# Leaf weights of a routed two-layer network kept on chip, and found by a register

## The chip, the cores and the metric

One core of a Trainium2 chip runs the program. The metric is the device time of one execution in microseconds, and the median of several runs is what counts.

## The reference

The input is 64 images of 3 x 96 x 96. Patches of 16 x 16 become 36 tokens of 256 numbers, and a class token makes it 37 per image. One attention layer with 16 heads and no softmax is added to the tokens. Then follow a layer norm and an attention whose queries, keys and values come from three trees. A tree of depth 4 sends each token, by the signs of four inner products, to one of 16 leaves, and the leaf applies its own small network of two layers:

```
hidden = relu(x @ w1[leaf] + b1[leaf])     # 256 -> 64
y      = hidden @ w2[leaf] + b2[leaf]      # 64 -> 256
q, k, v = tree_q(x), tree_k(x), tree_v(x)
out = h + softmax(q @ k.T / sqrt(256)) @ v
```

## The kernel before

Three images make a tile of 112 rows (111 are tokens), and 22 tiles make six groups, five of four tiles and one of two. In the first 435 us, which the change leaves alone but for one small constant, the kernel embeds the tokens and does the first attention, group by group, and scores the nodes of the three trees.

Then the tokens of each tree are sorted by leaf. VectorE counts ranks and gives each token a slot, such that every block of 128 slots belongs to one leaf; a tree has 35 blocks, so there are 105. `leaf_row` is a row of 105 integers on chip, the leaf of each block, and `leaf_ready` says that a tree's part of it is there. POOL scatters the normalised tokens into the DRAM buffers `xs0` to `xs2`, one indirect transfer per tile and tree (`L503`, 66 of them).

The blocks then pass through a pipeline of steps; step s works on several blocks at once. SP loads chunks of five blocks (`load_tokens`, three buffers) and stores chunks of results to `ys0` to `ys2` (`store_tokens`, two buffers). For every block SP also loads a register with the block's leaf and fetches that leaf's pack, 128 x 388 numbers with both layers' weights and biases (`load_leaf`, eight buffers `w_sb`). On PE, step s is `turn_tokens(s)` (two transposes, L1273), `up(s - 1)` (L1283) and `down(s - 2)` (L1291). In `up` the weights are the stationary operand and the turned tokens the moving one, so the hidden block comes out with the 64 hidden units on the partitions, as `down` wants it; a 65th column makes the row of ones that carries the second bias. A matmul of float32 shows in the trace as two weight loads and two matmuls. VectorE copies the turned tokens out of PSUM (`tokens_copy`, L967). ScalarE does the relu (L637) and copies the results (`y_copy`, L645).

When all stores of a tree have landed (`stores_done`), POOL gathers its rows back into token order (`L507`, 22 transfers a tree), queries first, then keys, then values. From step 80 on the steps also carry the second attention: four steps a group (`late_step`), which turn queries (`turn_qk(g, 0)`) and keys (`turn_qk(g, 1)`, which waits for that group's gathered keys), multiply them (`attend`, L1315), and turn the probabilities (`turn_probs`). The product with the values (`weigh`, L1332) and the stores of the output come after the last block, as the values are gathered. The order on every engine is written out by hand, and waits name semaphores.

Of the kernel before, what the change touches and what calls it, by code (L numbers as in the profile page):

```python
# [12 lines left out]
GROUPS = -(-TILES // GT)  # L13
# [20 lines left out]
UP_COLS = LEAF_W + 1  # L34
PACK = KD * UP_COLS + 2 + D
# [23 lines left out]
CONSTS2 = 9  # L59
# [3 lines left out]
XS_BUFS, W_BUFS, XT_BUFS, H_BUFS, Y_BUFS = 3, 8, 3, 3, 2  # L63
AT_XN = 0
AT_Q = AT_XN + TILES * D
AT_K = AT_Q + TILES * D
AT_XS = AT_K + TILES * D
AT_W = AT_XS + XS_BUFS * CHUNK * D
AT_XT = AT_W + W_BUFS * PACK
AT_H = AT_XT + XT_BUFS * KD * B  # L70
# [7 lines left out]
assert AT_Q >= WT and AT_K <= WK + WSIZE and AT_XS >= WQ and AT_XS + XS_BUFS * CHUNK * D <= WO  # L78


def build_program(nc, x, weights, pos, tok, ident, cols, bo, bv, mask, mask_bias, steer, prefix, node_w, thr, iota, packs, out):
# [9 lines left out]
    with ExitStack() as ctx:  # L91
# [22 lines left out]
        w_sb = over("w", AT_W, [128, W_BUFS, PACK])  # L114
# [27 lines left out]
        iota_sb = sb("iota_sb", [1, BLOCKS])  # L142
        stats = sb("stats", [R, GT, 6])
# [39 lines left out]
        turned_ps, hid_ps, down_ps = banks[0:2], banks[2:4], banks[4:6]  # L183
# [60 lines left out]
        w_in = [sem(f"w_in{i}") for i in range(W_BUFS)]  # L244
        turned = sem("turned")
        xsT_ready = sem("xsT_ready")
        up_done = sem("up_done")
        hid_ready = sem("hid_ready")
# [94 lines left out]
        def _(sp):  # L343
# [28 lines left out]
            for dst, src in ((steer_sb[:, :], steer), (prefix_sb[:, :, :].rearrange("p a r -> p (a r)"), prefix),  # L372
                             (node_sb[:, :, :].rearrange("p k n -> p (k n)"), node_w),
                             (thr_sb[:, :, :].rearrange("p a n -> p (a n)"), thr), (iota_sb[:, :], iota)):
                sp.dma_start(dst, src[:, :]).then_inc(consts2, 16)
# [11 lines left out]
            def load_leaf(i):  # L387
                tree = i // BLOCKS
                if i >= W_BUFS:
                    sp.wait_ge(down_done, i - W_BUFS + 1)  # L390
                if i % BLOCKS == 0:
                    sp.wait_ge(leaf_ready, tree + 1)
                leaf = sp.value_load(leaf_row[0:1, i:i + 1], min_val=0, max_val=LEAVES - 1)
                sp.dma_start(w_sb[:, i % W_BUFS, :],
                             packs[bass.ds(leaf + LEAVES * tree, 1), :, :].rearrange("l p n -> p (l n)")
                             ).then_inc(w_in[i % W_BUFS], 16)
# [16 lines left out]

            sp.wait_ge(wo_done, PAIRS * GROUPS)
            for i in range(W_BUFS):
                load_leaf(i)
            for c in range(XS_BUFS):
                load_tokens(c)
            for i in range(NBLOCKS):
                if i + W_BUFS < NBLOCKS:  # L420
                    load_leaf(i + W_BUFS)
                if i % CHUNK == CHUNK - 1:
                    store_tokens(i // CHUNK)
                    if i // CHUNK + XS_BUFS < NCHUNKS:
                        load_tokens(i // CHUNK + XS_BUFS)
# [102 lines left out]
        def _(act):  # L528
# [103 lines left out]
            def relu(i):  # L632
                act.wait_ge(up_done, i + 1)
                if i >= H_BUFS:
                    act.wait_ge(down_done, i - H_BUFS + 1)
                bias = w_sb[0:UP_COLS, i % W_BUFS, KD * UP_COLS:KD * UP_COLS + 1]
                nc.scalar.activation(hid[0:UP_COLS, i % H_BUFS, :], hid_ps[i % 2][0:UP_COLS, 0:B], ACT.Relu,  # L637
                                     bias=bias).then_inc(hid_ready, 1)
# [29 lines left out]
            for s in range(NBLOCKS + 2):  # L668
                if 1 <= s <= NBLOCKS:
                    relu(s - 1)  # L670
                if s >= 2:
                    y_copy(s - 2)
# [10 lines left out]
        def _(dve):  # L683
# [278 lines left out]

            def tokens_copy(i):
# [33 lines left out]
            for s in range(NBLOCKS):  # L997
                tokens_copy(s)
# [22 lines left out]
        def _(pe):  # L1021
# [254 lines left out]

            def up(i):
                pe.wait_ge(xsT_ready, i + 1)
                pe.wait_ge(w_in[i % W_BUFS], 16 * (i // W_BUFS + 1))
                if i >= 2:  # L1280
                    pe.wait_ge(hid_ready, i - 1)
                for k in range(KD):
                    last = nc.tensor.matmul(hid_ps[i % 2][0:UP_COLS, 0:B], w_sb[:, i % W_BUFS, k * UP_COLS:(k + 1) * UP_COLS],  # L1283
                                            xsT[:, i % XT_BUFS, k, :], start=(k == 0), stop=(k == KD - 1))
                last.then_inc(up_done, 1)

            def down(i):
                pe.wait_ge(hid_ready, i + 1)
                if i >= 2:
                    pe.wait_ge(y_ready, i - 1)  # L1290
                nc.tensor.matmul(down_ps[i % 2][:, 0:D], hid[0:UP_COLS, i % H_BUFS, :], w_sb[0:UP_COLS, i % W_BUFS, PACK - D:PACK],  # L1291
# [46 lines left out]
            for s in range(NBLOCKS + 2):  # L1338
# [4 lines left out]
                if s >= 2:  # L1343
                    down(s - 2)
# [12 lines left out]
def launch_arrays(i):  # L1357
# [52 lines left out]
    packs = np.zeros((TREES, LEAVES, 128, PACK), f)  # L1410
    for t, c in enumerate(trees):
        w1 = i[f"L0_ffn_{c}_w1"].reshape(LEAVES, KD, 128, LEAF_W)
        for k in range(KD):
            packs[t, :, :, k * UP_COLS:k * UP_COLS + LEAF_W] = w1[:, k]
# [28 lines left out]
```

## Time and profile before

| | |
|---|---|
| median of 3 runs | 722.46 us (720.47 to 722.98) |
| the profiled execution | 723.69 us |
| its span, first to last instruction | 721.7 us |
| mean granted TensorE clock | 0.916 of 2.4 GHz |
| PE matmuls busy | 590.7 us, 82% of the span |
| VectorE, ScalarE, POOL busy | 353.8, 244.1 and 203.8 us |
| transfers | 94.37 MB, mean 131 GB/s |

Busy shares are averages over stages with different limits, so they don't say what a stage waits for. PE's busy time counts overlapping matmuls, whose ends are modelled. The time outside the span is the launch around the program. L1283 is line 1283 of the kernel before.

### The profile page before, as it was taken

How to read it: one execution, taken by the hardware profiler on the slowest of the kernel's cores; microseconds unless marked ns; L12 is line 12 of the kernel's file. 1: busy time of each engine (PE TensorE's matmuls, PEld its weight loads, DVE VectorE, ACT ScalarE, POOL GpSimd, SP SyncE). 2: the span in 40 equal slices, each digit the busy share in tenths (PEclk: the TensorE clock that was granted, in tenths of full speed). 3: DMA queues.
4: the chain of work that ended last, by engine and by line, in shares of the span. 5: the costliest groups of instructions: out<-in, count | busy, mean ns of one | idle time of the engine just before them, and what ended most of it. 6: DMA issues, size and time to landing. Idle time of an engine off the chain costs nothing.

```text
span 721.7 us, 12083 instructions
## 1 busy us (share of the span) xinstructions
PE 590.7 (82%) x4535; PEld 535.6 (74%) x4535; DVE 353.8 (49%) x765; ACT 244.1 (34%) x524; POOL 203.8 (28%) x171
## 2 busy tenths in 40 slices
PE   5699999999999999999999882038787787778553
PEld 5699999989999899989998871037676676668432
DVE  4683756475748574766575747012222222344222
ACT  5352333233423251334232320014344444445500
POOL 1140013021301130021029022777725602710073
PEclk9899999999999999999999995559998899899867
DMA  9799002000200010000000001569999999956254
GB/s 325 257 386 370 2 2 77 1 1 1 78 1 1 1 40 2 1 1 1 1 2 1 1 1 31 166 214 302 345 338 306 338 308 310 306 163 194 75 143 138
DMA packets 71148, 94.37 MB, mean 131 GB/s; under 512 B 5842, under 2 KB 62658, under 8 KB 71090
## 3 DMA queue, kind: packets, MB, share of 16 engines
q1 hardware_dynamic: 64754, 78.45, 33.3%
q0 software_dynamic: 6336, 15.15, 6.6%
q8 instruction: 37, 0.61, 0.4%
q14 instruction: 21, 0.17, 0.1%
HBM read 55.96 MB, written 37.62 MB: 130 GB/s over the span
## 4 chain that ended last, share of the span: by engine, by line
PE 72%; issue 7%; DVE 7%; POOL 6%; DMA 4%; ACT 3%; SPq 1%; POOLq 0%; DVEq 0%; ACTq 0%
PE bank L1074 14%; PE bank L1063 9%; PE bank L1115 8%; PE bank L1032 7%; PE bank L1283 7%; PE bank L1087 7%; PE bank L1291 6%; PE bank L1103 5%; PE bank L1273 3%; POOL xs L503 3%; POOL over_v_got L507 3%; PE bank L1144 1%; PE bank L1305 1%; PE bank L1315 1%; DMA ys<-over_y 1%
## 5 line engine op out<-in xcount | busy, mean ns | idle before, releaser
L1074 PE MATMUL bank<-sb_xT,sb_arena 128*128 128x448 f32 (+1 forms) x576 | 120.4, 356 | 3.2 <-DVE sb_v_sb L746 1.9
L558 ACT ACTIVATE sb_q_pad<-bank,sb_cols_sb 64x448 fp32r<-64x448 f32 (+1 forms) x96 | 57.5, 599 | 159.0 <-PE bank L1074 158.4
L967 DVE COPY over_xsT<-bank 128x256 f32<-128x256 f32 x105 | 44.6, 425 | 130.7 <-PE bank L1273 130.6
L1074 PEld LDWEIGHTS bank<-sb_xT,sb_arena 128*128 128x128 f32 x576 | 99.0, 189 | 12.4 <-issue 3.8
L1283 PE MATMUL bank<-over_xsT,over_w 128*65 128x128 f32 x420 | 71.6, 299 | 28.4 <-issue 26.2
L756 DVE SCALAR_TENSOR_TENSOR sb_q_pad<-bank,sb_cols_sb,sb_q_pad 64x448 fp32r<-64x448 f32 (+1 forms) x96 | 61.8, 644 | 65.2 <-ACT sb_q_pad L558 64.0
L1283 PEld LDWEIGHTS bank<-over_xsT,over_w 128*65 128x65 f32 x420 | 54.7, 153 | 31.6 <-issue 28.3
L1273 PE MATMUL bank<-sb_id_sb,over_xs 128*128 128x128 f32 x210 | 44.1, 295 | 38.1 <-DMA over_xs<-xs 38.1
L503 POOL DMA_INDIRECT xs<-over_xn_all,sb_x_raw x66 | 62.4, 945 | 40.8 <-DVE sb_x_raw L954 21.0
L1115 PE MATMUL bank<-sb_arena,sb_pairT 128*112 128x256 f32 x528 | 73.7, 288 | 0.0
L637 ACT ACTIVATE over_hid<-bank,over_w 65x128 f32<-65x128 f32 x105 | 37.9, 361 | 105.6 <-PE bank L1283 104.1
L1291 PE MATMUL bank<-over_w,over_hid 65*128 65x256 f32 x210 | 70.2, 419 | 0.0
L1115 PEld LDWEIGHTS bank<-sb_arena,sb_pairT 128*112 128x112 f32 x528 | 64.5, 175 | 6.1 <-issue 0.4
L1063 PE MATMUL bank<-sb_arena,sb_xT 128*112 128x256 f32 x528 | 67.8, 285 | 1.5 <-DVE sb_xT L739 1.4
L1273 PEld LDWEIGHTS bank<-sb_id_sb,over_xs 128*128 128x128 f32 x210 | 31.5, 156 | 48.5 <-DMA over_xs<-xs 38.2
L1063 PEld LDWEIGHTS bank<-sb_arena,sb_xT 128*112 128x112 f32 x528 | 64.6, 179 | 2.0 <-issue 1.7
L1087 PE MATMUL bank<-sb_q_pad,sb_k_high 128*112 128x224 f32 x352 | 58.3, 269 | 0.3 <-DVE sb_s_sb L774 0.3
L1032 PE MATMUL bank<-sb_arena 128*112 128x256 f32 x396 | 49.5, 288 | 8.9 <-DVE sb_arena L687 8.9
L1032 PEld LDWEIGHTS bank<-sb_arena 128*112 128x112 f32 x396 | 48.6, 182 | 8.9 <-issue 8.9
L449 POOL TENSOR_TENSOR sb_arena<-sb_x_raw,sb_arena 128x1344 fp32r<-128x1344 f32 x9 | 29.1, 3236 | 88.3 <-ACT sb_arena L539 88.3
L1087 PEld LDWEIGHTS bank<-sb_q_pad,sb_k_high 128*112 128x112 f32 x352 | 51.5, 175 | 2.3 <-issue 0.8
L456 POOL TENSOR_TENSOR sb_xn<-sb_h_all,sb_mean 112x1024 f32<-112x1024 f32 x4 | 7.6, 1894 | 157.5 <-DVE sb_rstd L810 157.5
(107 smaller groups left out, 846.3 us busy)
## 6 DMA issues: line engine op xcount, KB each, us to landing
over_w<-packs SPq DMA_DIRECT2D x105, 194.0 KB, 4.3
xs<-sb_xT SPq DMA_DIRECT2D x3, 4480.0 KB, 26.0
over_xs<-xs SPq DMA_DIRECT2D x21, 640.0 KB, 7.1
ys<-over_y SPq DMA_DIRECT2D x21, 640.0 KB, 5.1
sb_x_raw<-x SPq DMA_DIRECT2D x11, 672.0 KB, 6.6
sb_h_all<-weights SPq DMA_DIRECT2D x9, 512.0 KB, 5.8
out<-over_out SPq DMA_DIRECT2D x5, 448.0 KB, 3.8
xs<-over_xn_all,sb_x_raw POOLq DMA_INDIRECT x66, 4.0
```

The source lines that it names most:

```text
L503: nc.gpsimd.indirect_dma_start(xs[tree][:, :], bass.IndirectOffsetOnAxis(ap=slots[:, tree, t:t + 1], axis=0), xn_all[0:R, t, :], None).the ...
L558: last = nc.scalar.activation(q_pad[rows, 0, j % 2, 0:nt, half, :], qk_banks(nt, j)[0][rows, 0:nt * R].rearrange("p (t r) -> p t r", r=R), ...
L756: last = nc.vector.scalar_tensor_tensor(q_pad[rows, 1, j % 2, 0:nt, half, :], qk_banks(nt, j)[0][rows, 0:nt * R].rearrange("p (t r) -> p t ...
L967: nc.vector.tensor_copy(xsT[:, i % XT_BUFS, :, :].rearrange("p k b -> p (k b)"), turned_ps[i % 2][:, 0:KD * B]).then_inc(xsT_ready, 1)
L1032: last = nc.tensor.matmul(embed_bank(nt, t // 2)[0:R, t % 2 * D:(t % 2 + 1) * D], arena[:, at:at + R], tok_w(k, b), start=(k == n == 0), s ...
L1063: last = nc.tensor.matmul(bank[0:R, t % 2 * D:(t % 2 + 1) * D], xT[:, a, k, t * R:(t + 1) * R], in_w(WV, k, quarter * D, D, b), start=(n = ...
L1074: last = nc.tensor.matmul(bank[:, 0:nt * R], in_w(at, k, 128 * j, 128, a), xT[:, b, k, 0:nt * R], start=(n == 0), stop=(n == 5))
L1087: last = nc.tensor.matmul(s_ps[t // 2][0:R, t % 2 * 2 * R:(t % 2 + 1) * 2 * R], (k_low if a else k_high)[:, j % 2, t * R:(t + 1) * R], q_p ...
L1115: last = nc.tensor.matmul(wo_acc[t // 2][0:R, t % 2 * D:(t % 2 + 1) * D], pairT[:, j % 2, a, t * R:(t + 1) * R], out_w(WO, j, 0, D, b), st ...
L1273: last = nc.tensor.transpose(turned_ps[i % 2][:, k * B:(k + 1) * B], xs_sb[:, c % XS_BUFS, at, k * 128:(k + 1) * 128], id_sb[:, :])
L1283: last = nc.tensor.matmul(hid_ps[i % 2][0:UP_COLS, 0:B], w_sb[:, i % W_BUFS, k * UP_COLS:(k + 1) * UP_COLS], xsT[:, i % XT_BUFS, k, :], st ...
L1291: nc.tensor.matmul(down_ps[i % 2][:, 0:D], hid[0:UP_COLS, i % H_BUFS, :], w_sb[0:UP_COLS, i % W_BUFS, PACK - D:PACK], start=True, stop=Tru ...
```

## The change

The packs are gone. Both layers' weights of all 16 leaves of a tree are loaded at once (`load_weights`: 128 x 2048 numbers for the first layer, 65 x 4096 for the second with its bias as the last row), each tree into a place of its own in the arena, so all three can be resident; the first biases of all leaves are one more constant, `b1_sb`. PE loads a block's leaf into a register and takes the weights as the moving operand at an address computed from it. In `up` the stationary operand is therefore the turned tokens, and the hidden block comes out with the tokens on the partitions (`up_ps`). VectorE copies it out (`up_copy`), PE turns it back (`turn_hidden`), and ScalarE, which also loads the leaf into a register, adds the leaf's bias and does the relu. `hid` holds a constant row of ones. The pipeline is one step deeper, and `up_ps` and `hid_ps` have one bank each.

```diff
         xs_sb = over("xs", AT_XS, [128, XS_BUFS, CHUNK, D])
-        w_sb = over("w", AT_W, [128, W_BUFS, PACK])
+        w1_sb = [over(f"w1_{t}", at, [128, W1_TREE]) for t, at in enumerate((AT_Q, AT_K, AT_XN))]
+        w2_sb = [over(f"w2_{t}", at + W1_TREE, [128, W2_TREE]) for t, at in enumerate((AT_Q, AT_K, AT_XN))]
+        up_sb = over("up", AT_UP, [128, H_BUFS, LEAF_W])
...
         side = banks[7]
-        turned_ps, hid_ps, down_ps = banks[0:2], banks[2:4], banks[4:6]
+        turned_ps, up_ps, hid_ps, down_ps = banks[0:2], banks[2], banks[3], banks[4:6]
...
                              (node_sb[:, :, :].rearrange("p k n -> p (k n)"), node_w),
-                             (thr_sb[:, :, :].rearrange("p a n -> p (a n)"), thr), (iota_sb[:, :], iota)):
+                             (thr_sb[:, :, :].rearrange("p a n -> p (a n)"), thr), (iota_sb[:, :], iota), (b1_sb[:, :], b1)):
...
-            def load_leaf(i):
-                tree = i // BLOCKS
-                if i >= W_BUFS:
-                    sp.wait_ge(down_done, i - W_BUFS + 1)
-                if i % BLOCKS == 0:
-                    sp.wait_ge(leaf_ready, tree + 1)
-                leaf = sp.value_load(leaf_row[0:1, i:i + 1], min_val=0, max_val=LEAVES - 1)
-                sp.dma_start(w_sb[:, i % W_BUFS, :],
-                             packs[bass.ds(leaf + LEAVES * tree, 1), :, :].rearrange("l p n -> p (l n)")
-                             ).then_inc(w_in[i % W_BUFS], 16)
+            def load_weights(tree):
+                sp.dma_start(w1_sb[tree][:, :], w1[tree, :, :]).then_inc(w_in[tree], 16)
+                sp.dma_start(w2_sb[tree][0:LEAF_W + 1, :], w2[tree, :, :]).then_inc(w_in[tree], 16)
...
+            sp.wait_ge(tok_done, 2 * (GROUPS - 1) + TAIL // 2)
+            sp.wait_ge(q_done, PAIRS * GROUPS)
+            sp.wait_ge(k_done, PAIRS * GROUPS)
+            load_weights(0)
             sp.wait_ge(wo_done, PAIRS * GROUPS)
-            for i in range(W_BUFS):
-                load_leaf(i)
             for c in range(XS_BUFS):
                 load_tokens(c)
-            for i in range(NBLOCKS):
-                if i + W_BUFS < NBLOCKS:
-                    load_leaf(i + W_BUFS)
-                if i % CHUNK == CHUNK - 1:
-                    store_tokens(i // CHUNK)
-                    if i // CHUNK + XS_BUFS < NCHUNKS:
-                        load_tokens(i // CHUNK + XS_BUFS)
+            load_weights(1)
+            for c in range(NCHUNKS):
+                store_tokens(c)
+                if c + XS_BUFS == 2 * CHUNKS:
+                    sp.wait_ge(scattered[2], 16 * TILES)
+                    load_weights(2)
+                if c + XS_BUFS < NCHUNKS:
+                    load_tokens(c + XS_BUFS)
...
             def relu(i):
-                act.wait_ge(up_done, i + 1)
+                leaf = act.value_load(leaf_row[0:1, i:i + 1], min_val=0, max_val=LEAVES - 1)
+                act.wait_ge(hid_done, i + 1)
                 if i >= H_BUFS:
                     act.wait_ge(down_done, i - H_BUFS + 1)
-                bias = w_sb[0:UP_COLS, i % W_BUFS, KD * UP_COLS:KD * UP_COLS + 1]
-                nc.scalar.activation(hid[0:UP_COLS, i % H_BUFS, :], hid_ps[i % 2][0:UP_COLS, 0:B], ACT.Relu,
-                                     bias=bias).then_inc(hid_ready, 1)
+                nc.scalar.activation(hid[0:LEAF_W, i % H_BUFS, :], hid_ps[0:LEAF_W, 0:B], ACT.Relu,
+                                     bias=b1_sb[:, bass.ds(leaf + LEAVES * (i // BLOCKS), 1)]).then_inc(hid_ready, 1)
...
-            for s in range(NBLOCKS + 2):
-                if 1 <= s <= NBLOCKS:
-                    relu(s - 1)
-                if s >= 2:
-                    y_copy(s - 2)
+            for s in range(NBLOCKS + 3):
+                if s % BLOCKS == 0 and s < NBLOCKS:
+                    act.wait_ge(leaf_ready, s // BLOCKS + 1)
+                if 2 <= s <= NBLOCKS + 1:
+                    relu(s - 2)
+                if s >= 3:
+                    y_copy(s - 3)
...
+            nc.vector.memset(hid[LEAF_W:LEAF_W + 1, :, :], 1.0).then_inc(ones_set, 1)
+            def up_copy(i):
+                dve.wait_ge(up_done, i + 1)
+                if i >= H_BUFS:
+                    dve.wait_ge(hid_done, i - H_BUFS + 1)
+                nc.vector.tensor_copy(up_sb[:, i % H_BUFS, :], up_ps[:, 0:LEAF_W]).then_inc(up_ready, 1)
...
-            for s in range(NBLOCKS):
-                tokens_copy(s)
+            for s in range(NBLOCKS + 1):
+                if s < NBLOCKS:
+                    tokens_copy(s)
+                if s >= 1:
+                    up_copy(s - 1)
...
+            leaf_of = {}
             def up(i):
+                tree = i // BLOCKS
+                if i % BLOCKS == 0:
+                    pe.wait_ge(leaf_ready, tree + 1)
+                    pe.wait_ge(w_in[tree], 32)
+                leaf_of[i] = leaf = pe.value_load(leaf_row[0:1, i:i + 1], min_val=0, max_val=LEAVES - 1)
                 pe.wait_ge(xsT_ready, i + 1)
-                pe.wait_ge(w_in[i % W_BUFS], 16 * (i // W_BUFS + 1))
-                if i >= 2:
-                    pe.wait_ge(hid_ready, i - 1)
+                if i:
+                    pe.wait_ge(up_ready, i)
                 for k in range(KD):
-                    last = nc.tensor.matmul(hid_ps[i % 2][0:UP_COLS, 0:B], w_sb[:, i % W_BUFS, k * UP_COLS:(k + 1) * UP_COLS],
-                                            xsT[:, i % XT_BUFS, k, :], start=(k == 0), stop=(k == KD - 1))
+                    last = nc.tensor.matmul(up_ps[:, 0:LEAF_W], xsT[:, i % XT_BUFS, k, :],
+                                            w1_sb[tree][:, bass.ds(leaf * W1_LEAF + k * LEAF_W, LEAF_W)],
+                                            start=(k == 0), stop=(k == KD - 1))
                 last.then_inc(up_done, 1)
+            def turn_hidden(i):
+                pe.wait_ge(up_ready, i + 1)
+                if i:
+                    pe.wait_ge(hid_ready, i)
+                nc.tensor.transpose(hid_ps[0:LEAF_W, 0:B], up_sb[:, i % H_BUFS, :], id_sb[:, :]).then_inc(hid_done, 1)
             def down(i):
+                tree = i // BLOCKS
                 pe.wait_ge(hid_ready, i + 1)
+                if i == 0:
+                    pe.wait_ge(ones_set, 1)
                 if i >= 2:
                     pe.wait_ge(y_ready, i - 1)
-                nc.tensor.matmul(down_ps[i % 2][:, 0:D], hid[0:UP_COLS, i % H_BUFS, :], w_sb[0:UP_COLS, i % W_BUFS, PACK - D:PACK],
+                nc.tensor.matmul(down_ps[i % 2][:, 0:D], hid[0:LEAF_W + 1, i % H_BUFS, :],
+                                 w2_sb[tree][0:LEAF_W + 1, bass.ds(leaf_of.pop(i) * W2_LEAF, D)],
...
-            for s in range(NBLOCKS + 2):
+            for s in range(NBLOCKS + 3):
                 if s < NBLOCKS:
                     turn_tokens(s)
                 if 1 <= s <= NBLOCKS:
                     up(s - 1)
-                if s >= 2:
-                    down(s - 2)
+                if 2 <= s <= NBLOCKS + 1:
+                    turn_hidden(s - 2)
+                if s >= 3:
+                    down(s - 3)
...
```

## Rows read from the trace of the kernel before

**Rows 1.** Chain that ended last, landmarks: start us, us, what.
```profile
479.87 0.70 PE bank L1273 x2
...
601.55 4.38 DMA ys<-over_y
...
617.52 1.75 PE bank L1305 x8
...
680.75 3.16 DMA ys<-over_y
```

**Rows 2.** The same chain, close up, 500 to 545 us.
```profile
512.12 0.44 PE bank L1283 x4
512.56 0.43 PE bank L1291 x2
512.99 0.22 PE bank L1273 x2
...
540.78 2.55 issue
543.33 1.09 PE bank L1283 x4
```

**Rows 3.** Stretches: busy us of each engine, granted clock, DMA share, GB/s.
```profile
500.00:530.00 30.00, 22.75 (x134) 19.45 (x133) 6.80 (x16) 12.17 (x34) 21.65 (x23) 0.86 1.02 347
560.00:570.00 10.00, 8.07 (x40) 6.97 (x40) 2.12 (x5) 3.73 (x10) 7.56 (x9) 0.71 1.08 334
```

**Rows 4.** DMA issues and queue, from 440 us: count, KB each, us to landing.
```profile
q0 software_dynamic: 6336, 15.15, 16.9%
...
over_w<-packs SPq DMA_DIRECT2D x105, 194.0 KB, 4.3
over_xs<-xs SPq DMA_DIRECT2D x21, 640.0 KB, 7.1
ys<-over_y SPq DMA_DIRECT2D x21, 640.0 KB, 5.1
```

**Rows 5.** Chain in the late attention steps.
```profile
621.02 1.59 PE bank L1315 x16
...
644.65 1.59 PE bank L1315 x16
...
661.30 0.77 PE bank L1305 x8
...
665.02 1.59 PE bank L1315 x16
```

**Rows 6.** Lines 393 and 394 on SP's queue: ns min/median/max, first and last start.
```profile
L393 SPq TENSOR_LOAD <-sb_x_raw x105: 263/275/1627, 447.0 to 665.1; - x105
L393 SPq FUSED_REGOPS  x105: 152/152/181, 447.5 to 665.4; - x105
...
L394 SPq FUSED_REGOPS  x105: 42/51/56, 447.8 to 665.6; - x105
...
L394 SPq DMA_DIRECT2D over_w<-packs x105: 337/338/1706, 447.9 to 665.8; - x105
```

**Rows 7.** A wait of line 1281 on PE's queue.
```profile
L1281 PEldq EVENT_SEMAPHORE  x103: 51/51/5032, 482.6 to 677.5; - x103
```

**Rows 8.** Timeline, PE, a run of small products.
```profile
435.08 0.65 PE L1161 MATMUL bank<-sb_chosen,sb_prefix_sb 112*112 112x48 bf16 x10
```

**Rows 9.** Groups by line, from 440 us: count, busy us, mean ns, idle.
```profile
L503 POOL DMA_INDIRECT xs<-over_xn_all,sb_x_raw x66 | 62.4, 945 | 40.8 <-DVE sb_x_raw L954 21.0 <-issue 19.8
...
L967 DVE COPY over_xsT<-bank 128x256 f32<-128x256 f32 x105 | 44.6, 425 | 130.7 <-PE bank L1273 130.6
...
L645 ACT ACTIVATE over_y<-bank 128x256 f32<-128x256 f32 x105 | 40.1, 382 | 18.9 <-PE bank L1291 8.1 <-DMA ys<-over_y 5.9
L637 ACT ACTIVATE over_hid<-bank,over_w 65x128 f32<-65x128 f32 x105 | 37.9, 361 | 105.6 <-PE bank L1283 104.1
```

**Rows 10.** Waits in the first 90 us: total us, times, longest.
```profile
DVE sb_v_sb L746 <- DMA sb_iota_sb<-iota: 4.0, 1, 4.0
```

More of the change, by code:

```diff
@@ L33 @@
 SLOTS_PER_TREE = BLOCKS * B
-UP_COLS = LEAF_W + 1
-PACK = KD * UP_COLS + 2 + D
+W1_LEAF, W2_LEAF = KD * LEAF_W, D
+W1_TREE, W2_TREE = LEAVES * W1_LEAF, LEAVES * W2_LEAF
 ROUND = 1.5 * 2.0 ** 23
@@ L58 @@
 CONSTS = 4
-CONSTS2 = 9
-XS_BUFS, W_BUFS, XT_BUFS, H_BUFS, Y_BUFS = 3, 8, 3, 3, 2
+CONSTS2 = 10
+XS_BUFS, XT_BUFS, H_BUFS, Y_BUFS = 3, 3, 3, 2
+PLACE = W1_TREE + W2_TREE
 AT_XN = 0
[L65 to L70, printed above, removed]
+AT_Q = AT_XN + PLACE
+AT_K = AT_Q + PLACE
+AT_XS = AT_K + PLACE
+AT_XT = AT_XS + XS_BUFS * CHUNK * D
+AT_UP = AT_XT + XT_BUFS * KD * B
+AT_H = AT_UP + H_BUFS * LEAF_W
 AT_Y = AT_H + H_BUFS * B
@@ L77, with build_program @@
 assert AT_PROBST + TILES * ROWS <= ARENA + BEHIND
-assert AT_Q >= WT and AT_K <= WK + WSIZE and AT_XS >= WQ and AT_XS + XS_BUFS * CHUNK * D <= WO
-def build_program(nc, x, weights, pos, tok, ident, cols, bo, bv, mask, mask_bias, steer, prefix, node_w, thr, iota, packs, out):
+assert PLACE >= TILES * D and AT_Q >= WT and AT_K <= WK and AT_XS <= WO
+def build_program(nc, x, weights, pos, tok, ident, cols, bo, bv, mask, mask_bias, steer, prefix, node_w, thr, iota, b1, w1, w2, out):
     f32, f32r, bf16, i32 = mybir.dt.float32, mybir.dt.float32r, mybir.dt.bfloat16, mybir.dt.int32
@@ L142, in build_program @@
         iota_sb = sb("iota_sb", [1, BLOCKS])
+        b1_sb = sb("b1_sb", [LEAF_W, LEAF_ROWS])
         stats = sb("stats", [R, GT, 6])
@@ L243, in build_program @@
         xs_in = [sem(f"xs_in{i}") for i in range(XS_BUFS)]
-        w_in = [sem(f"w_in{i}") for i in range(W_BUFS)]
+        w_in = [sem(f"w_in{t}") for t in range(TREES)]
+        ones_set = sem("ones_set")
         turned = sem("turned")
@@ L247, in build_program @@
         up_done = sem("up_done")
+        up_ready = sem("up_ready")
+        hid_done = sem("hid_done")
         hid_ready = sem("hid_ready")
@@ L1409, in launch_arrays @@
     cols = np.stack([*i["L0_attn_bq"].reshape(PAIRS, 128), *i["L0_attn_bk"].reshape(PAIRS, 128), node_b], 1)
[L1410 to L1414, printed above, removed]
-        packs[t, :, :LEAF_W, KD * UP_COLS] = i[f"L0_ffn_{c}_b1"]
-        packs[t, :, LEAF_W, KD * UP_COLS] = 1.0
-        packs[t, :, :LEAF_W, PACK - D:] = i[f"L0_ffn_{c}_w2"]
-        packs[t, :, LEAF_W, PACK - D:] = i[f"L0_ffn_{c}_b2"]
+    w1 = np.stack([i[f"L0_ffn_{c}_w1"].reshape(LEAVES, KD, 128, LEAF_W).transpose(2, 0, 1, 3).reshape(128, -1) for c in trees])
+    w2 = np.stack([np.concatenate([i[f"L0_ffn_{c}_w2"], i[f"L0_ffn_{c}_b2"][:, None, :]], 1).transpose(1, 0, 2)
+                   .reshape(LEAF_W + 1, -1) for c in trees])
+    b1 = np.concatenate([i[f"L0_ffn_{c}_b1"] for c in trees]).T
     bf = mybir.dt.np(mybir.dt.bfloat16)
@@ L1426, in launch_arrays @@
         thr=np.tile(thr.reshape(1, -1), (ROWS, 1)), iota=B * np.arange(BLOCKS, dtype=f).reshape(1, -1),
-        packs=packs.reshape(LEAF_ROWS, 128, PACK))
+        b1=b1, w1=w1, w2=w2)
 def kernel(**inputs):
```

## The prediction

> **What bounds the kernel now.** I read the chain of work that ended last first, then the stretches, the DMA issues, and single lines. The chain gives the landmarks of the last 40% of the span [rows 1]: the first block's transposes at 479.9 us, the landing of tree 1's last store (601.6 + 4.4 = 605.9), then the first gathers of `k_got` for the attention, on whose landing the late attention steps begin at 617.5, tree 2's last store at 680.8, and the end at 721.7. From 479.9 to 605.9 PE runs blocks, and what is to be seen is that it isn't PE that sets their pace. At full clock a block takes 0.44 (up) + 0.43 (down) + 0.22 (two transposes) = 1.09 us [rows 2], but the 70 blocks of trees 0 and 1 take 126 us, 1.8 each. Between them PE waits 2.6 us at a time for something that is no engine, and the blocks after such a gap take twice as long at the lower clock [rows 2]. In those stretches the DMA engines are busy the whole time at 334 to 347 GB/s, while the granted clock averages 0.71 to 0.86 [rows 3]: this stage is bound by transfers, and then by the cold clock that their gaps leave.
>
> I check this by bytes [rows 4]. From 479.9, when the first tokens have landed, to 605.9, the queues move 70 leaf packs (those of blocks 8 to 77) of 0.199 MB = 13.9 MB, 15 more token loads and 14 stores of 0.655 MB = 19.0, some 39 scatters and 22 gathers of 15.15 / 132 = 0.115 MB = 7.0: together 39.9 MB in 126 us, 317 GB/s. One third of it is leaf packs.
>
> **The change, part by part.**
>
> *Leaf packs out, whole trees in.* A tree is (128 x 2048 + 65 x 4096) x 4 B = 2.11 MB. Tree 0's is asked for before the sort, where transfers are idle; only two lie in the stretch. Bytes: 39.9 - 13.9 + 4.2 = 30.2 MB. At the same 317 GB/s that is 95.3 us, so the last store lands at 575; at the best rate of a stretch, 347, at 567. SP also loses 105 register loads and DMA issues; its stores stood behind them in the queue.
>
> *PE's execution.* Up moves 64 weight columns past 128 loaded token columns instead of the reverse. Below, by columns moved, it costs half of 0.44 = 0.22; above, by the nearest row that loads 128 columns (eight transposes of queries in 0.77 [rows 5], 0.096 each), four cost 0.38. The added transpose of the hidden block costs 0.11, as one of L1273; down is unchanged. Sum 0.98 to 1.14, I take 1.06: nothing gained or lost by itself. The Trainium skill ("TensorE: Matmul & The Clock Gate", LDWEIGHTS) has a load cost its columns over 1.2 GHz, 107 ns for 128. By that up would cost 0.43 and the block 1.19 us, but the row at 0.096 speaks against it.
>
> *PE's queue.* Each block now has a register load on PE, ahead of `up`, and three moving operands with an address from it. No row shows PE do this; the nearest are SP's, for the same `leaf_row` [rows 6]: load 0.275, register arithmetic 0.152, address 0.051, so 0.48 without the gaps between; the last one starts at 665.1 and its address at 665.6, so about 0.6 with them. Two more addresses: 0.05 to 0.09 each. Three waits that stand as instructions of their own, at 0.051 [rows 7]: 0.15. Eighteen weight loads and matmuls pass the queue: below nothing, above 0.033 each (ten pairs in 0.65 [rows 8]), 0.59. Sum 0.75 to 1.54; I take 0.62 + 0.18 + 0.15 + 0.25 = 1.2 us, with a little under half of the passing, since the passing of ready matmuls can lie under execution. Queued behind the load are `up`, the turn of the hidden block and `down`; ahead of it are a `down` and two transposes (0.65 us) that keep the array busy meanwhile. So I take PE's pace as 1.2 us a block, the queue just ahead of the array. Then block 69's output is ready after 73 steps at 479.9 + 87.6 = 567.5 and its store lands 4.8 later, at 572.
>
> *DVE and ACT.* DVE's copy of 128 x 256 takes 0.425 [rows 9]; the added one of 128 x 64 less than that, so at most 0.85 per block, under 1.2. ACT has 0.361 + 0.382 = 0.74 [rows 9] and gets a load with an address, 0.48 to 0.62. The load stands ahead of the wait for the turned block; at worst it starts when the y copy is let go: 0.62 + 0.36 = 0.98. Both are covered by 1.2; without that cover they would set 1.0. `up_ps` and `hid_ps` are single, so PE waits for the copy and the relu of the block before, but each was released almost a step earlier.
>
> *DMAs moved.* `load_weights(1)` stands after the first three token loads and costs them nothing. `load_weights(2)` stands on SP's queue between chunk 11's store and chunk 14's load: 0.66 + 2.11 + 0.66 MB at 317 GB/s are 10.8 us, against some 7.5 steps (9 us) until PE wants chunk 14. I add 3 us of stall to the transfers' 575: the store lands at 578. Tree 0's weights and `ones_set` lie in idle time ahead of the sort. `b1` joins the constants at the start, behind `iota`, on whose landing VectorE waits 4 us [rows 10]; one more issue there costs SP some 0.34 us [rows 6], and I add 0.4.
>
> *What is late next.* The first gathers of keys wait for that store and for POOL. POOL's 66 scatters of (62.4 + 19.8) / 66 = 1.25 us from 446 on end near 528.5 [rows 9], q's 22 gathers follow, to 556, so the store decides. Then 11.6 us as now (605.9 to 617.5): late steps start at 589.6 instead of 617.5. They last to 680.8, 63.2 us. A group of four steps runs 11.8 us at first (621.0 to 644.7 for two) and 10.2 later (644.7 to 665.0 [rows 5]), where its own chain through the softmax paces it and a slower block is partly hidden. I put the difference, 3.2 us, down to transfers still crowded at first. I take 63.2 + 1.1 for the pipeline's extra step - 3 = 61.3. Tree 2's last store then goes at 650.9, and the 41 us behind it (gathers of values on POOL, last product, stores) are untouched: 691.9, and 692.3 with `b1`. The profiled execution took 723.69 us, 2 us more than its span of 721.7 and 1.2 above the median of the runs shown, so I forecast 694 on its scale, and the difference to the median lies inside the range.
>
> **The rivals.**
>
> *Tokens and stores bound (708).* Chunk c + 3's load is asked for one step later than now, and two y buffers leave a store 5 blocks to land. Landing medians are 7.1 and 5.1 us with the engines full [rows 4]. If a chunk then takes 7 us, 1.4 a block, tree 1's store lands at 479.9 + 102 + 4.8 = 587, and the end comes 9 us later than forecast, 3 to 5 more for late steps: 708. For it: the loads stay in full use. Against: a third of the traffic is gone.
>
> *Costlier loads or addresses on PE (717).* If a block takes 1.5 us in PE's queue, the store lands at 594, late steps start at 606, and three of four steps in six groups grow by 0.4: 606 + 61.3 + 7 + 41 + 2 = 717. SP's longest load [rows 6] shows that this can be had. At 1.57 nothing is left of the gain. The Trainium skill ("DMA: Bandwidth & Descriptors", Latency and other measured facts) has a floor of about 600 ns for such a load; by that my 1.2 would become 1.5, this rival. SP's median of 275 ns is the measured one.
>
> *Slower: PE's queue empties for each load (760).* If the load starts only when the array is idle, a block is 1.06 + 0.26 + 0.64 = 1.96 us, with 0.26 for the way of the last product out of the array (two transposes took 0.70 at the lower clock, where their pace is 0.44 [rows 1, 2]) and 0.64 for a load with its address. The store lands at 628, late steps start at 640 and last some 77: 640 + 77 + 41 + 2 = 760. It decides from 1.57 us a block on. For it: no row shows a load beside matmuls. Against: waits on PE's queue take 0.051 us beside running matmuls [rows 7].
>
> *Slower: the clock stays at its lower level (765).* At 1.2 GHz a block takes twice 1.06 = 2.1 us, as in the rows behind the gap [rows 2]. Against: it fell behind gaps of 2.6 us; the new gaps are 0.2 us in 1.2.
>
> *The transfers weren't the bound (722).* Then nothing moves. Against: the bytes above.
>
> **How the numbers follow.** Forecast, 683 to 703: 0.54. Tokens and stores: 0.13. Costly loads: 0.12. Emptied queue: 0.10. Low clock: 0.06. No effect: 0.05. The lower end is the 347 GB/s case: 8 us sooner, 686, then 683 with no stall on chunk 14, and 681 if the early late steps lose 2 us more of their waits. The upper end takes in the costly loads up to PE's dearest sum (1.54 us a block, worked as above 721) with chunk 14's stall of 3 us and as much again for a cold clock behind it, 728; what lies outside is mostly the two slow cases. About 0.3%, 2 us, is what a measurement of this kernel can tell from no change. Faster by more: 0.54 + 0.13 + 0.10 of the third = 0.77; same 0.06; slower 0.17.
>
> **What would show it.** Right: tree 1's last store lands between 565 and 585; register loads on PE near 0.28 us with matmuls running beside them; 1.1 to 1.3 us between successive `down`s where tokens are there; a clock over 0.9 from 480 to 570. Wrong: blocks of 1.5 us or more with PE idle and nothing named but issue; PE waiting for `xs` for more than 10 us in all; late steps that start at 590 but take over 70 us, which would put the price of the load there.

## The result, and the profile after

The change made the kernel slower: 783.6 us median of four runs (782.7 to 784.9) against 722.6 us (720.5 to 723.0), a ratio of 1.085 with a 95% interval of 1.083 to 1.088. The forecast was 694 us, with 681 to 728 as its range. What came is the rival with the chance of 0.06, the clock at its lower level, but 19 us beyond its price of 765. Ratios, here and below, leave out executions that took over 1.5% longer than the fastest of the same kernel, while the times listed are those of all.

The page's second part, the 780.7 us span in 40 slices of 19.5 us (busy share and granted clock in tenths), shows where:

```profile
PE   5699999999999999999988403999999999788836
...
PEclk9899999999999999999999655555555555878755
DMA  9797002000100100000002127774366466431145
```

From the 26th digit on (488 us) PE is at 9 and the clock at 5, to 650 us: an array that the profile never shows idle, at 1.2 GHz. (The fives just ahead of it are PE's idle time before the first tokens.) The stretches say it in numbers (busy us of PE, its weight loads, VectorE, ScalarE and POOL; clock; DMA share; GB/s):

```profile
500.00:530.00 30.00, 30.00 (x122) 26.09 (x121) 8.47 (x27) 10.25 (x28) 21.77 (x24) 0.50 0.66 208
530.00:560.00 30.00, 30.00 (x123) 26.27 (x123) 9.00 (x28) 9.71 (x26) 0.00 (x0) 0.50 0.43 132
...
680.00:710.00 30.00, 23.81 (x157) 21.40 (x156) 12.34 (x34) 14.09 (x49) 0.00 (x0) 0.81 0.29 88
```

Against [rows 3] two things changed. The DMA engines no longer work the whole time, 208 and 132 GB/s where there were 347 and 334, and from the first tokens to the last block PE waits for none of them, so the transfers have stopped being the bound, as forecast. And PE has no gaps, but its clock is 0.50 where it averaged 0.71 to 0.86. The chain of work that ended last shows a block at that clock, and the later landmarks:

```profile
534.41 0.75 PE bank L1307 x4
535.16 0.21 PE bank L1316
535.37 0.85 PE bank L1325 x2
536.23 0.43 PE bank L1291 x2
536.65 0.75 PE bank L1307 x4
...
663.29 1.49 PE bank L1340 x8
...
740.95 3.28 DMA ys<-over_y
```

One block is 0.75 (up) + 0.21 (turn of the hidden block) + 0.85 (down) + 0.43 (turns of tokens) = 2.24 us, against 1.09 at full clock before [rows 2]. POOL's timeline gives the landing of tree 1's last store, for which the first gather of keys waits:

```profile
646.60 0.93 POOL L512 DMA_INDIRECT over_k_got<-ys,sb_x_raw  x1 [51.66 <-DMA ys<-over_y]
```

Before, that store had landed at 605.9 [rows 1]; it is 40 us later. The late steps run from 663.3 to 741.0, 78 us where they took 63 [rows 1], and the 40 us behind them are as before (41). PE's register loads (L1302), ns min/median/max, first and last start:

```profile
L1302 PEldq TENSOR_LOAD <-sb_x_raw x105: 296/302/1468, 480.4 to 736.5; - x105
L1302 PEldq FUSED_REGOPS  x105: 151/151/165, 480.9 to 736.8; - x105
```

The register loads cost about what SP's did (302 ns at the median against 275 [rows 6]), and the array works beside them.

### The profile page after: what moved, and what is told of

It reads as the page before. It is cut to its first block, busy times and chain, and to the rows that moved or that the text cites. A ratio compares the mean times of both kernels' runs of the same rounds, so it can differ in the third digit from the quotient of the medians.

```text
span 780.7 us, 13032 instructions
## 1 busy us (share of the span) xinstructions
PE 683.9 (88%) x4640; PEld 614.4 (79%) x4640; DVE 377.4 (48%) x871; ACT 245.1 (31%) x524; POOL 203.8 (26%) x171
## 4 chain that ended last, share of the span: by engine, by line
PE 79%; DVE 6%; POOL 5%; issue 3%; ACT 3%; DMA 3%; SPq 0%; POOLq 0%; ACTq 0%; DVEq 0%
PE bank L1092 13%; PE bank L1325 10%; PE bank L1307 9%; PE bank L1133 8%; PE bank L1081 7%; PE bank L1050 6%; PE bank L1105 6%; PE bank L1291 5%; PE bank L1121 5%; POOL xs L508 3%; PE bank L1316 3%; POOL over_v_got L512 2%; PE bank L1340 2%; PE bank L1350 1%; PE bank L1162 1%
## 5 line engine op out<-in xcount | busy, mean ns | idle before, releaser
L1325 PE MATMUL bank<-over_w,over_hid 65*128 x210 | 103.5, 593 | 0.1
L1307 PEld LDWEIGHTS bank<-over_w,over_xsT 128*128 128x128 f32 x420 | 95.5, 313 | 3.1 <-issue 3.1
L1291 PE MATMUL bank<-sb_id_sb,over_xs 128*128 128x128 f32 x210 | 62.9, 401 | 38.0 <-DMA over_xs<-xs 38.0
L1307 PE MATMUL bank<-over_w,over_xsT 128*128 x420 | 95.3, 378 | 0.8 <-issue 0.5
L1291 PEld LDWEIGHTS bank<-sb_id_sb,over_xs 128*128 128x128 f32 x210 | 44.5, 218 | 60.2 <-DMA over_xs<-xs 38.1
L642 ACT ACTIVATE over_hid<-bank,sb_b_sb 64x128 f32<-64x128 f32 x105 | 38.0, 362 | 148.2 <-PE bank L1316 148.1
L1325 PEld LDWEIGHTS bank<-over_w,over_hid 65*128 65x128 f32 x210 | 53.4, 312 | 0.7 <-issue 0.5
```

The source lines that it names most:

```text
L1291: last = nc.tensor.transpose(turned_ps[i % 2][:, k * B:(k + 1) * B], xs_sb[:, c % XS_BUFS, at, k * 128:(k + 1) * 128], id_sb[:, :])
L1307: last = nc.tensor.matmul(up_ps[:, 0:LEAF_W], xsT[:, i % XT_BUFS, k, :], w1_sb[tree][:, bass.ds(leaf * W1_LEAF + k * LEAF_W, LEAF_W)], sta ...
L1325: nc.tensor.matmul(down_ps[i % 2][:, 0:D], hid[0:LEAF_W + 1, i % H_BUFS, :], w2_sb[tree][0:LEAF_W + 1, bass.ds(leaf_of.pop(i) * W2_LEAF, D ...
```

## The experiments

Each ratio is against the kernel before, run on the same chip beside it. Blocks per stretch come from its count of products: nine a block in the changed kernel, twelve with plain turns, eight with the old orientation. The texts on record weigh four theories. Mix: the set of products that the new orientation gives PE goes with the low clock. Register: PE's loads and address arithmetic hold the array up. Start: the clock is low because the stage begins after idle time. Column, from the half packs on: changing between 64 and 128 columns of the stationary operand leaves holes, time between two products beyond what their passes take.

**Packs as before, tokens stationary.** The kernel before, with only the orientation changed:

```diff
-  matmul(hid_ps[i % 2][0:UP_COLS, 0:B], w_sb[..k..], xsT[..k..])
+  matmul(up_ps[:, 0:UP_COLS], xsT[..k..], w_sb[..k..])    # then VectorE's copy and turn_hidden
```

> The kernel before with its packs fetched by DMA, but with the tokens as the stationary operand in `up` (65 columns moved), VectorE's copy, and the turn of the hidden block. No register on PE, no resident weights. Mix theory: the clock goes to 0.5 in the block stage here too, a block takes 2.2 us or more, and the time is 770 to 800 us though the transfers are those of the kernel before. Register theory: like the kernel before, 715 to 735 us. Start theory: between the two, since the gaps of the transfers remain; it gives no number.

776.2 us (764 to 784), ratio 1.064 (1.052 to 1.075). The stretch from 530 to 560:

```profile
530.00:560.00 30.00, 30.00 (x123) 26.30 (x122) 8.70 (x27) 10.10 (x27) 0.00 (x0) 0.50 0.73 228
```

The clock is 0.50 and a block takes 2.2 us, without a register and without resident weights. The orientation, with the copy and the turn that come with it, brings the low clock. `turn_hidden` loads 65 columns here and 64 in the changed kernel, so a load of 64 isn't needed for it.

**No register.** The changed kernel with every block taking leaf 7 at a fixed address (its output is that of one leaf):

```diff
-  leaf = pe.value_load(leaf_row[0:1, i:i + 1], ...)        # ScalarE's likewise
+  leaf = 7
```

> The changed kernel without any register: PE and ScalarE take leaf 7's weights and bias for every block at fixed addresses, so the output is that of one leaf, not the reference's. Register theory: the time falls to 690 to 715 us with the clock above 0.9. Mix theory and start theory: the clock stays at 0.5 from 500 to 640 us, and the time within 1% of the changed kernel, 776 to 787 us; where the clock is at its full level late in the run, blocks get shorter by up to 0.2 us, since the queue's pace no longer counts.

771.7 us (765 to 778), ratio 1.063 (1.056 to 1.071), 4 us under the range given; 500 to 650 us at 0.50. The register theory falls for the clock. The 12 us less come late: tree 2's last store leaves at 729.4 instead of 740.9, with a clock of 1.00 instead of 0.81 from 680 to 710. There the changed kernel's own products are seen at full clock, between the late attention's (a stretch, then the chain):

```profile
680.00:710.00 30.00, 23.86 (x207) 21.84 (x207) 15.06 (x42) 17.97 (x57) 0.00 (x0) 1.00 0.34 104
...
683.37 0.22 PE bank L1291 x2
683.59 0.39 PE bank L1307 x4
684.09 0.43 PE bank L1325 x2
```

With 0.11 for the turn of the hidden block, which this view leaves out, a block is 0.22 + 0.39 + 0.11 + 0.43 = 1.15 us. The 2.24 of the changed kernel is about twice that, so its time is the clock's and not that of waits hidden in a busy array.

**Wide up.** The changed kernel, with each product of `up` moving 128 columns, the second half unused:

```diff
-  matmul(up_ps[:, 0:LEAF_W], xsT[..k..], w1_sb[tree][:, bass.ds(..., LEAF_W)])
+  matmul(up_ps[:, 0:2 * LEAF_W], xsT[..k..], w1_sb[tree][:, bass.ds(..., 2 * LEAF_W)])
```

> The changed kernel, but each product of `up` moves 128 columns instead of 64; the second half of its output is not used. The loads of 128 columns set the pace of those products (0.107 us at full clock, 0.213 at half), so the wider ones cost at most a few hundredths of a microsecond per block. If it is the narrowness of the moved operand that goes with the low clock: the clock rises above 0.8 in the block stage and the time falls to 700 to 730 us. If it is the added turn of the hidden block, the register, or the start: clock 0.5 and within 0.7% of the changed kernel, 778 to 789 us.

734.2 us (732 to 737), ratio 1.015 (1.009 to 1.021): 49 us less than the changed kernel, for columns that nobody reads. A stretch of it:

```profile
530.00:560.00 30.00, 26.87 (x172) 21.45 (x171) 12.26 (x38) 13.36 (x38) 8.99 (x10) 1.00 0.68 201
```

The chain of waits (start us, us, what):

```profile
574.01 0.64 PE bank L1307 x4
...
574.76 0.43 PE bank L1325 x2
575.20 0.22 PE bank L1291 x2
575.41 0.59 PE bank L1307 x4
...
585.91 12.29 DMA over_xs<-xs
```

The clock is 1.00, with the orientation, the copy, the turn of the hidden block and the registers as in the changed kernel; the time is 4 us above the range given. Yet a block takes 1.40 us here (574.01 to 575.41), and 1.57 on the mean of 530 to 560 (172 / 9 products in 30 us). And chunk 14's tokens, issued behind the third tree's two weight loads, land 12.3 us later; PE waited 4.1 us for them.

**Wide up without a register.** Both edits together; again the output of one leaf.

> The wide form of `up` (128 columns moved), and no register: leaf 7 for every block, so the output isn't the reference's. At full clock this prices the register loads. With them the wide form took 1.46 us between one block's transposes and the next's and 734 us. If the queue's chain of a load, its arithmetic and the first address leaves the array empty for 0.1 to 0.3 us in each block: 1.15 to 1.35 us a block, 715 to 727 us. If the array alone sets that pace: 1.44 to 1.48 us, 730 to 737 us. The wait for chunk 14 behind the third tree's weights (4 us in the wide form) stays or grows.

705.0 us (703 to 707), ratio 0.976 (0.971 to 0.982), below every bound given. A stretch, and the chain of an array without holes:

```profile
530.00:560.00 30.00, 29.43 (x218) 26.60 (x217) 15.58 (x48) 18.07 (x49) 19.55 (x21) 1.00 0.96 293
...
535.27 0.45 PE bank L1307 x4
535.72 0.11 PE bank L1316
535.83 0.43 PE bank L1325 x2
536.26 0.22 PE bank L1291 x2
```

A block is 0.45 + 0.11 + 0.43 + 0.22 = 1.21 us, and 1.24 on the mean (218 / 9). So at full clock the registers cost 29 us, a block 0.19 by the chains and 0.33 by the means.

**A busy array before the stage.** The changed kernel, with products that nobody reads in PE's idle 38 us:

```diff
+  for n in range(41):
+      nc.tensor.matmul(o_ps[0:R, 0:2 * D], id_sb[0:R, 0:R], flat(h_all[0:R, 0:2, :]), start=True, stop=True)
```

> The changed kernel, but in the 38 us before the first tokens land PE runs 41 float32 products of 112 x 112 by 112 x 512 that nobody reads. Start theory (the narrow mix can't raise the clock, but would keep it): the clock is 1.0 at 480 us and stays above 0.9 until 560, blocks take 1.35 to 1.45 us, the time is 715 to 740 us. Mix theory (the mix can't hold it either): the clock falls to 0.5 within some 20 us of the first block, and the time is 774 to 786 us.

778.9 us (772 to 787), ratio 1.076 (1.066 to 1.085). Stretches, the idle time that the added products fill first:

```profile
470.00:480.00 10.00, 9.43 (x22) 3.54 (x21) 0.00 (x0) 0.00 (x0) 7.55 (x9) 1.00 0.46 147
480.00:490.00 10.00, 9.03 (x44) 7.48 (x45) 3.58 (x11) 2.34 (x7) 7.55 (x8) 0.69 1.06 371
490.00:500.00 10.00, 10.00 (x44) 8.85 (x43) 3.02 (x9) 3.25 (x9) 7.54 (x8) 0.50 0.83 251
```

The clock was 1.00 at 480 and 0.50 from the third block on. It fell behind waits of 0.2 to 0.6 us between the first products, 1.5 us in all, and then stayed at 0.50 to 660 us with PE busy throughout. So the start isn't the cause: begun at full clock, the stage loses it and doesn't get it back. Whether this stream would hold the full clock without those first waits isn't shown.

**Plain turns.** The three transposes of a block as products with the identity:

```diff
-  nc.tensor.transpose(turned_ps[..], xs_sb[..], id_sb[:, :])
+  nc.tensor.matmul(turned_ps[..], xs_sb[..], id_sb[:, :], start=True, stop=True)    # turn_hidden likewise
```

> The changed kernel, but the three turns of a block (two of tokens, one of the hidden block) are plain float32 products with the identity as the moving operand, which cost two passes where a transpose costs one: 0.11 us more each at full clock, 0.21 at half. After the last runs the theory is that the narrow products of `up` go with the low clock (with 128 columns moved in them it was 1.00). If that narrowness alone matters, more work elsewhere doesn't help: clock 0.5, blocks of 2.24 + 0.64 = 2.9 us, 820 to 850 us. If the set of products as a whole matters, or the transposes: the clock is above 0.9, blocks take 1.5 to 1.75 us, and the time is 725 to 755 us, less than the changed kernel's though it does more work.

796.3 us (789, 796, 797 and 889), ratio 1.100 (1.091 to 1.108). The clock rises, as the theory of the set as a whole has it, but its time is missed:

```profile
530.00:560.00 30.00, 30.00 (x201) 25.35 (x199) 9.99 (x33) 12.20 (x33) 3.76 (x4) 1.00 0.50 150
...
620.00:650.00 30.00, 30.00 (x109) 24.26 (x109) 5.84 (x18) 6.70 (x18) 16.59 (x18) 0.50 0.52 152
```

The chain of waits (start us, us, what):

```profile
531.31 0.63 PE bank L1326 x2
531.94 0.45 PE bank L1291 x4
532.38 0.39 PE bank L1308 x4
532.78 0.36 PE bank L1317 x2
```

With narrow products in `up`, but plain turns, the clock is 1.00 until 614 us, and falls to 0.50 behind the wait for chunk 14 (2.7 us). So narrowness is not enough by itself. But from 620 to 650 the same stream, with PE never idle, stays at 0.50: the products alone don't settle the level either. At full clock a block is 0.63 + 0.45 + 0.39 + 0.36 = 1.83 us, 0.34 more than its passes: `turn_hidden`, which loads 64 columns, takes 0.36 where two passes are 0.22, and the `down` behind it 0.63 for 0.43.

**The old orientation from resident weights.** The weights stay on chip; VectorE copies a block's first-layer weights into a small buffer, and `up` is as before the change:

```diff
+  nc.vector.tensor_copy(st_sb[:, i % XT_BUFS, :], w1_sb[tree][:, bass.ds(leaf * W1_LEAF, W1_LEAF)])
-  matmul(up_ps[:, 0:LEAF_W], xsT[..k..], w1_sb[tree][:, bass.ds(..)])    # and no turn_hidden
+  matmul(hid_ps[i % 2][0:LEAF_W, 0:B], st_sb[:, .., k * LEAF_W:(k + 1) * LEAF_W], xsT[..k..])
```

> The trees' weights stay on chip as in the changed kernel, but VectorE copies a block's 128 x 128 first-layer weights, found by a register, into a small buffer, and PE uses them as the stationary operand: `up` is hidden-major as in the kernel before, and there is no turn of the hidden block. PE still loads a register per block, for `down`. Mix theory (what keeps the clock at 1.2 GHz is the set of products per block that the new orientation gives PE): the granted clock from 500 to 620 us is above 0.9, a block takes 1.1 to 1.4 us, and the time is 690 to 710 us. Register theory (the loads and address arithmetic in PE's queue keep the array waiting, and it counts as busy only by the model): the clock stays near 0.5, blocks take about 2.1 us, 760 to 790 us. Start theory (the clock is low when the stage begins after some 40 us without matmuls, and an unbroken stream of this kind never lifts it): also 0.5 and 760 to 790 us.

731, 748, 812 and 813 us, with mean clocks of 0.914, 0.891, 0.806 and 0.800: neither theory's number, and no verdict. One kernel comes with either clock.

**Half packs.** The same, with the second layer and both biases by DMA, so that PE has no register:

```diff
+  sp.dma_start(w_sb[0:LEAF_W + 1, i % W_BUFS, :], packs[bass.ds(leaf + LEAVES * tree, 1), :, :]...)
```

> A version that might beat both. The first layer's weights stay on chip, and VectorE copies a block's, found by a register, into a small buffer, so PE runs exactly the kernel before's instructions, without registers. The second layer's weights and both biases still come by DMA, 65 x 264 numbers a block. Bytes from 480 us to tree 1's last store: 39.9 - 13.9 + 70 x 0.069 + 2 x 1.05 = 32.9 MB, at 317 GB/s 104 us. If the clock behaves as in the kernel before: the store lands at 580 to 592, and the time is 695 to 712 us. If PE without the transfers' gaps can be caught at the lower level, as in the profiled execution of the kernel with the copied stationary operand: a block 2.13 us, 765 to 785 us. If the transfers' rate falls with the smaller packs: no gain, 720 us.

815.2 us (803 to 822), ratio 1.117 (1.107 to 1.128), worse than all cases named. Its chain:

```profile
537.62 0.43 PE bank L1307 x2
538.04 1.05 PE bank L1318 x4
539.09 1.15 PE bank L1328 x2
```

`up` takes 1.05 and `down` 1.15 us, where twice the 0.44 and 0.43 of full clock [rows 2] would be 0.88 and 0.86. This form and the one before it load 64 columns in `up` and 128 elsewhere; the kernel before loads 65, for its row of ones.

**Half packs, 65 columns,** and **all resident, 65 columns.** One zero column more in the small buffer, the ones from the bias again:

```diff
-  matmul(hid_ps[i % 2][0:LEAF_W, 0:B], st_sb[:, .., k * LEAF_W:(k + 1) * LEAF_W], ...)
+  matmul(hid_ps[i % 2][0:UP_COLS, 0:B], st_sb[:, .., k, :], ...)    # UP_COLS = LEAF_W + 1
```

> As the half packs, but the stationary operand of `up` has 65 columns, as in the kernel before, instead of 64. In the runs with 64 columns (copied stationary, half packs) a block took 2.58 to 2.62 us at the lower clock, 0.45 more than its products, with holes of 0.14 us ahead of `up` and ahead of `down`, and of 0.16 inside `down`; the plain turns of a 64-column block had them at full clock too (0.09 and 0.10). Column theory: it is the step from 64 to 128 columns and back that empties the array, and the holes keep the clock low. Then the 65th column closes them: a block is 1.09 to 1.15 us at a clock above 0.85, tree 1's last store lands at 575 to 592, and the time is 695 to 712 us. Rival, the waits on VectorE's copies make the holes: they stay, 2.6 us a block, 800 us. Second rival, the kernel before needed the transfers' gaps to keep its clock up: no holes, but 0.5 and 2.13 us a block, 765 us.

> As the copied stationary operand with all weights on chip, with 65 columns instead of 64; PE still loads a register per block for `down`'s address. This is the changed kernel with the orientation of `up` alone undone. Column theory with the mix theory: the holes close, the clock is above 0.9, a block takes 1.2 to 1.4 us (the queue's chain behind the register load), and the time is 695 to 715 us. Rival (VectorE's copies, or the register, make the holes): 2.5 us a block at the lower clock in some executions, 730 to 812 us, as with 64.

Half packs: 728.6 us (725 to 737), ratio 1.008 (1.004 to 1.011), 87 us less than with 64 columns. Where its clock is low, behind a gap, the chain shows `up` and `down` without the holes:

```profile
565.93 0.85 PE bank L1319 x4
566.78 0.85 PE bank L1329 x2
```

PE waits for packs, 15.4 us in all, and the forecast of 695 to 712 is missed. All resident: **706.2 us (701 to 714), ratio 0.972 (0.965 to 0.979), faster than both kernels.** A stretch of it (from the execution of 713.9 us):

```profile
530.00:560.00 30.00, 27.41 (x190) 23.11 (x190) 14.90 (x48) 16.60 (x48) 17.35 (x19) 1.00 0.90 271
```

The chain of waits (start us, us, what):

```profile
540.07 0.22 PE bank L1294 x2
540.29 0.44 PE bank L1311 x4
540.72 0.43 PE bank L1322 x2
541.16 0.22 PE bank L1294 x2
541.38 0.32 issue
541.70 0.62 PE bank L1311 x4
```

Where the queue keeps up, a block is 1.09 us at full clock, without holes; where it doesn't, 1.41 with an "issue" of 0.32 (540.29 to 541.70). The mean is 1.26 (190 / 8). That the 65th column closes the holes is shown, since nothing else on PE differs. The clock is up with it; that it was the holes that kept it down isn't shown apart, and one execution with 64 columns had a mean of 0.914. Together with the packs as before, this shows the orientation as the cause of the change's loss: undone, with the 65th column, the same resident weights gain. With 64 columns undoing it wasn't enough.

**A leaner load, earlier weights.** The wide form without bounds on the register, third tree's weights three chunks earlier:

```diff
-  pe.value_load(leaf_row[0:1, i:i + 1], min_val=0, max_val=LEAVES - 1)
+  pe.value_load(leaf_row[0:1, i:i + 1])
-  if c + XS_BUFS == 2 * CHUNKS:
+  if c + XS_BUFS == 2 * CHUNKS - 3:
```

> The wide form of `up` (128 columns moved) with one instruction fewer per register load (no bounds check), and with the third tree's weights asked for three chunks earlier, ahead of chunk 11. In the wide form chunk 14's tokens landed 12.3 us after their issue because those weights stood ahead of them, PE waited some 4 us, and the clock fell. If that stall and the queue's chain are what is left of the loss: no stall, blocks of 1.35 to 1.42 us, 712 to 724 us against 734. If the stall only moves to chunk 11, or the check cost nothing: 728 to 736 us.

785.7 us (781 to 789), ratio 1.083 (1.076 to 1.091): a plain miss. A stretch of it:

```profile
530.00:560.00 30.00, 26.97 (x128) 17.46 (x126) 9.09 (x28) 10.43 (x29) 0.00 (x0) 0.98 0.45 133
```

What the queue does for `up` (ns min/median/max):

```profile
L1307 PEldq FUSED_REGOPS  x420: 37/105/186, 481.8 to 739.2; - x140
...
L1307 PEldq SEQ_ASSERT  x210: 18/18/24, 482.0 to 739.1; - x105
```

The check and the arithmetic moved from the load to each use, 420 pieces of arithmetic and 210 checks where the wide form had 210 and none at that line. At clock 0.98 a block takes 2.1 us (128 / 9). The same array work, at 0.98 to 1.00 of the clock, is paced by the queue: 1.24, 1.57 and 2.1 us on the mean with no, some and more register work.

**The best form with earlier weights.** The all-resident form with 65 columns and that second edit alone:

> The kernel with the copied stationary operand of 65 columns, and the third tree's weights asked for three chunks earlier (ahead of chunk 11 instead of chunk 14). In the execution profiled before, chunk 14's tokens landed 13.5 us after their issue, PE waited 8 us in all for tokens after the first, and the clock fell to 0.83 in the stretch behind it. If that stall is what is left: it goes, tree 1's last store lands some 8 us sooner than 591, and the time is 692 to 702 us. If the stall only moves to chunk 11, where the transfers are busier: 703 to 710 us.

711.8 us (710 to 717), ratio 0.986 (0.981 to 0.990); no gain, and 2 us above the rival's range. The stall moved, as the rival said, and grew: chunk 11's tokens were 18.2 us on their way, beside the gathers of queries, and PE waited 10.9 us for them.

```profile
547.16 18.15 DMA over_xs<-xs
```

## Why the prediction was wrong, step by step

*What bounded the kernel: right.* With the packs gone the DMA share is 0.66 and 0.43 in the stretches above, and PE waits for no transfer between the first tokens and the last block. That is at the lower clock; in the wide form without a register the share is 0.96 again, with PE busy 29.43 of 30 us.

*"At 1.2 GHz a block takes twice 1.06 ... Against: it fell behind gaps of 2.6 us; the new gaps are 0.2 us in 1.2": this step failed,* and it cost 49 to 67 of the 90 us. It took the gaps for the only thing that lowers the clock. Before, the clock did fall behind them [rows 2]; but the changed kernel's stream has no gap and is at 1.2 GHz, and stays there even where the stage begins at 2.4 GHz (busy array). That it is the orientation: with it alone the clock is low (packs as before), with it undone, and 65 columns, it is full (all resident, 65 columns: 1.00 from 530 to 560). Within it, moving 128 columns in `up`, or turning with plain products, was each enough to bring the full clock for 100 us or more. Yet the plain turns were then at 0.50 without a gap, and the changed kernel's own blocks, between the products of the late steps, at 1.00 (no register). What sets the level stays open. What the prediction could have seen is only that it had no row of this stream at full clock: a new mix of products needed a chance of its own, larger than 0.06. Its price was low too: 765 is given without a working, for blocks of 2.1 us; they took 2.24, and the late steps 78 us.

*"Up ... I take 1.06: nothing gained or lost by itself": mis-sized, by little.* Four pairs (a weight load and a matmul) of `up` were to cost 0.22 to 0.38. At full clock they take 0.39 (no register, plain turns), and the block 1.15, just above the upper end of the sum, 1.14. So half the columns moved saved 0.05 of 0.44, and the added turn cost 0.11. The rule of the Trainium skill ("TensorE: Matmul & The Clock Gate", LDWEIGHTS) that I set aside, 107 ns for a load of 128 columns, gave 0.43 and 1.19. The trace lies under that, at 0.39 / 4 = 0.098 a pair, beside the row of 0.096 [rows 5].

*"I take PE's pace as 1.2 us a block": mis-sized.* The load itself cost what was said, 302 ns at the median, beside running matmuls, so the rival of the emptied queue is refuted. But the sum (whose lowest case adds up to 0.73, not 0.75) took too little of the queue: its pace at full clock is 1.40 us, and 1.57 with the loads that take long (up to 1.5 us): 705 without registers, 734 with them. That is the costlier-loads rival's price. Had the clock stayed up, that rival would have come, and at its limit, 1.57 us, where the prediction itself left nothing of the gain; the wide form's 734 us is even a loss.

*The stall on chunk 14: the place right, the size too small.* 3 us said, 4.1 in the wide form, 7.7 in the all-resident one with 65 columns, 8.5 in the wide form without a register, the more the faster PE runs, and half clock behind it. At the lower clock the changed kernel doesn't have it.

*What is late next: right at full clock.* There the store decides the gathers and PE waits for them (3.5 us in the wide form without a register). In the changed kernel no such wait is recorded: PE comes to the late steps at its own slow pace. The tail of 41 us is untouched. The late steps grew by 15 us, to 78; without a register, at a clock of 1.00, they take 66.

*VectorE and ScalarE are covered: right.* PE waited for copies and relu 0.4 us in all. In the wide form the profile puts 12.6 us of waits on the copy of the tokens, but 0.2 without a register, so these are the queue's.

The ledger of the miss, 784 - 694: clock 49 (784 to 734; 51 by the two ratios), registers 29 (734 to 705; 28 by the ratios), the rest 11. Taken in the other order the registers cost 12 (784 to 772) and the clock 67 (772 to 705). Without registers a block's 1.21 us is the 1.2 that I took, and tree 1's last store lands at 588.0 instead of 578: most of the rest is the larger stall on chunk 14 and the half clock behind it.

## What to carry to other kernels

Swapping the operands of a product keeps its arithmetic and can change the clock that PE gets: a stage that ran at 2.4 GHz has to be measured again, and a stage without gaps can still run at 1.2. Take weights off the transfers without touching the array's instructions first: a copy by an engine with time to spare did that here for 16 us gained, with a 65th column, where turning the product round lost 61. And price a register on PE by its whole chain in the queue, per use and not per load.

## What the runs showed of the hardware beside this

- A stationary operand of 64 columns between others of 128 leaves holes: at the lower clock `up` took 1.05 us instead of 0.85 and `down` 1.15 instead of 0.85, and 65 columns closed them (815 to 729 us). The Trainium skill ("TensorEngine Tiling (Array Packing)", Key Properties) says that a change of tiling mode drains the array; the holes at plain products would fit that, but no run shows whether 64 columns are such a change. The trace shows no hole at the 64-column transpose in the wide form without a register, 0.11 us and followed at once by `down`.
- A float32 product that moves 64 columns past a loaded 128 costs nearly as much as one that moves 128: 0.39 and 0.45 us for four, at full clock.
- An array that the profile shows idle nowhere stayed at 1.2 GHz for 160 us (488 to 650), and came back only with the late steps.
